# Transformer layer on one core: work of the first batch and of the gate moved between VectorE, ScalarE and GpSimd

## The diff under test

In the first batch the eight q biases and the rotation of k go from GpSimd to VectorE, while GpSimd keeps q's rotation; k's rotation takes its scratch from AO. The high parts of the first four turned halves are written by ScalarE straight from PSUM, ahead of its copy of the same bank, and VectorE subtracts. For all batches the gate's shift by the maximum and its last product are GpSimd's, with VectorE keeping maximum, sum and reciprocal; the steps of the gate's exp and of its sum are each one later.

```diff
@@ SyncE, turn_heads
-                sp.wait_ge(rope_done, 2 * ROPE_TILES * (b + 1))
+                sp.wait_ge(rope_done, ROPE_TILES * (2 * b + 1))
+                if b == 0:
+                    sp.wait_ge(k_turned, ROPE_TILES)
@@ GpSimd, rope(b)
-                for n, A in enumerate((QP[b % 2], KP)):
+                for n, A in enumerate((QP[b % 2], KP) if b else (QP[0],)):
@@ GpSimd
+            def shift_logits(b):
+                pool.wait_ge(top_ready, b + 1)
+                if b:
+                    pool.wait_ge(scored, b)
+                nc.gpsimd.tensor_tensor(shifted[:], LG[:], top[:].unsqueeze(2).to_broadcast([P, TT, E]),
+                                        ALU.subtract).then_inc(shifted_ready, 1)
+
+            def scores(b):
+                pool.wait_ge(total_ready, b + 1)
+                nc.gpsimd.tensor_tensor(SC[:, :, b * E:b * E + E], powers[:],
+                                        total[:].unsqueeze(2).to_broadcast([P, TT, E]), ALU.mult).then_inc(scored, 1)
...
-            for i in TILES:
-                bias_q(0, i)
-                if i == TILES[1]:
-                    rope(0)
+            rope(0)
...
+                if b and S == 52:
+                    shift_logits(b - 1)
+                if b and S == 57:
+                    scores(b - 1)
...
             scale(UNITS * B - 1)
+            shift_logits(B - 1)
+            scores(B - 1)
@@ VectorE
-            def shift_logits(b):
+            def top_logits(b):
                 dve.wait_ge(rot_done, done(("lg", b, 3)))
-                own.inc(nc.vector.reduce_max(top[:], LG[:], AX.X))
-                own.wait(dve)
-                nc.vector.tensor_tensor(shifted[:], LG[:], top[:].unsqueeze(2).to_broadcast([P, TT, E]),
-                                        ALU.subtract).then_inc(shifted_ready, 1)
-
-            def finish_gates(b):
+                if b:
+                    dve.wait_ge(shifted_ready, b)
+                nc.vector.reduce_max(top[:], LG[:], AX.X).then_inc(top_ready, 1)
+
+            def total_powers(b):
                 dve.wait_ge(powers_ready, b + 1)
+                if b:
+                    dve.wait_ge(scored, b)
                 own.inc(nc.vector.reduce_sum(total[:], powers[:], AX.X))
                 own.wait(dve)
-                own.inc(nc.vector.reciprocal(total[:], total[:]))
-                own.wait(dve)
-                own.inc(nc.vector.tensor_tensor(SC[:, :, b * E:b * E + E], powers[:],
-                                                total[:].unsqueeze(2).to_broadcast([P, TT, E]), ALU.mult))
+                nc.vector.reciprocal(total[:], total[:]).then_inc(total_ready, 1)
...
-            for item in HEAD[:4]:
-                split(item, XH, XL, xs_ready)
+            for n, (_, _, h, half) in enumerate(HEAD[:4]):
+                c = slice(512 * half, 512 * half + 512)
+                dve.wait_ge(first_high, n + 1)
+                dve.wait_ge(rot_done, done(HEAD[n]))
+                nc.vector.tensor_tensor(XL[:, h, c], XT[:, h, c], XH[:, h, c].bitcast(F32), ALU.subtract
+                                        ).then_inc(xs_ready, 1)
+
+            def first_bias(i):
+                dve.wait_ge(rot_done, done(("q", 0, i)))
+                nc.vector.tensor_tensor(QP[0][:, :, i, :, 0:HD], QS[TILES.index(i) % 2][:].rearrange("p (g j c) -> p g j c", j=4, c=HD),
+                                        b_q[:].rearrange("p (g j c) -> p g j c", j=4, c=HD), ALU.add).then_inc(q_biased, 1)
+
+            def first_rope_k():
+                dve.wait_ge(rot_done, done(("k", 0, 7)))
+                ...
+                for t in range(ROPE_TILES):
+                    a = KP[:, :, TT - ROPE_TILES + t, :, 0:HD]
+                    ...
+                    nc.vector.tensor_tensor(k1[:, t], a, over(cosb, 0, HD), ALU.mult)
+                    nc.vector.tensor_tensor(k2[:, t, :, :, 0:h], a[:, :, :, h:HD], over(sinb, 0, h), ALU.mult)
+                    own.inc(nc.vector.tensor_tensor(k2[:, t, :, :, h:HD], a[:, :, :, 0:h], over(sinb, h, HD), ALU.mult))
+                own.wait(dve)
+                for t in range(ROPE_TILES):
+                    a = KP[:, :, TT - ROPE_TILES + t, :, 0:HD]
+                    nc.vector.tensor_tensor(a, k1[:, t], k2[:, t], ALU.add).then_inc(k_turned, 1)
+
+            for i in TILES:
+                first_bias(i)
+                if i == TILES[1]:
+                    first_rope_k()
...
-                if prev and S == 52:
-                    shift_logits(b - 1)
-                if prev and S == 55:
-                    finish_gates(b - 1)
+                if prev and S == 52:
+                    top_logits(b - 1)
+                if prev and S == 56:
+                    total_powers(b - 1)
@@ ScalarE
+                    if kind == "xt" and b == 0:
+                        nc.scalar.copy(XH[:, h, 512 * half:512 * half + 512], R[:]).then_inc(first_high, 1)
                     out = nc.scalar.copy(XT[:, h, 512 * half:512 * half + 512], R[:])
...
-                if V >= STEPS and V % STEPS == 53:
+                if V >= STEPS and V % STEPS == 54:
                     gate_powers(V // STEPS - 1)
```

More of the change, by code:

```diff
@@ L226, in attention @@
         xs_ready = sem("xs_ready")
+        first_high = sem("first_high")
+        k_turned = sem("k_turned")
         as_ready = sem("as_ready")
@@ L244, in attention @@
         powers_ready = sem("powers_ready")
+        top_ready = sem("top_ready")
+        scored = sem("scored")
+        total_ready = sem("total_ready")
         dve_own = sem("dve_own")
@@ L359, in rope @@
                     own.wait(pool)
-                for n, A in enumerate((QP[b % 2], KP)):
+                for n, A in enumerate((QP[b % 2], KP) if b else (QP[0],)):
                     if n:
-                        pool.wait_ge(rope_done, ROPE_TILES * (2 * b + 1))
+                        pool.wait_ge(rope_done, ROPE_TILES * 2 * b)
                     h = HD // 2
@@ L441, in statistics @@
                 if part == 0:
-                    pool.wait_ge(rope_done, 2 * ROPE_TILES * max(b, 1))
+                    pool.wait_ge(rope_done, ROPE_TILES * (2 * max(b, 1) - 1))
                     pool.wait_ge(xa_in, 16 * (b + 1))
@@ L653, in _, with over @@
             nc.vector.tensor_tensor(WL[:], W_raw[:], WH[:].bitcast(F32), ALU.subtract).then_inc(wl_ready, 1)
-            for item in HEAD[:4]:
-                split(item, XH, XL, xs_ready)
+            for n, (_, _, h, half) in enumerate(HEAD[:4]):
[10 more added lines that the diff above has]
+                dve.wait_ge(rot_done, done(("k", 0, 7)))
+                h = HD // 2
+                k1, k2 = [AO[:].rearrange("p a c -> p (a c)").bitcast(BF16)[:, 512 * n:512 * n + 512].rearrange(
+                    "p (t g j c) -> p t g j c", t=ROPE_TILES, g=G, j=4) for n in range(2)]
+                for t in range(ROPE_TILES):
+                    a = KP[:, :, TT - ROPE_TILES + t, :, 0:HD]
+                    def over(c, lo, hi):
+                        return c[:, t, lo:hi].unsqueeze(1).unsqueeze(1).to_broadcast([P, G, 4, hi - lo])
+                    nc.vector.tensor_tensor(k1[:, t], a, over(cosb, 0, HD), ALU.mult)
[9 more added lines that the diff above has]
+                    first_rope_k()
             for V in range(-LEAD, LAST):
@@ L699, in _ @@
             normalise(1, B, XN2, XR, xn2_ready)
-            shift_logits(B - 1)
-            finish_gates(B - 1)
+            top_logits(B - 1)
+            total_powers(B - 1)
         @block.scalar
```

## What the kernel has to compute

```python
B, T, H, NH, HD = 8, 1024, 256, 16, 16
h = layernorm(x)
q, k, v = heads(h @ wq + bq), heads(h @ wk), heads(h @ wv + bv)
# in bfloat16; only the last 256 tokens of each sequence are turned
q_pat = q_pat * cos + rotate_half(q_pat) * sin
k_pat = k_pat * cos + rotate_half(k_pat) * sin
x = x + softmax(q @ k.T / sqrt(HD)) @ v @ wo + bo
h = layernorm(x)
scores = softmax(h @ gate_w.T)              # (8, 1024, 16)
topk_w, topk_idx = top_k(scores.T, 128)     # each expert takes 128 tokens of a batch
x = x + experts(h, topk_idx, topk_w) + shared_expert(h)
```

## Baseline

| | |
|---|---|
| time, median of 3 | 2329.29 us |
| profiled execution | 2329.34 us, span 2327.6 us |
| PE busy | 2177.5 us (94%) |
| DVE (VectorE) busy | 1858.8 us (80%) |
| ACT (ScalarE) busy | 1560.0 us (67%) |
| POOL (GpSimd) busy | 1060.1 us (46%) |
| DVE row maxima, line 604 | 2048 of 682 ns, 1281.1 us busy, 64.8 us idle before |
| ACT exponentials, line 718 | 2048 of 610 ns, 1118.4 us busy |

### Profiler output for the unedited kernel

The page is one execution under the profiler, slowest core; times in us unless marked ns, Lnnn a source line. Parts: engine busy times, 40 slices in busy tenths (PEclk is TensorE's granted clock), DMA queues, the critical chain, the costliest instruction groups (busy, mean ns, idle before and its releaser), DMA issues. The chain is left out here.

```text
span 2327.6 us, 42123 instructions
## 1 busy us (share of the span) xinstructions
PE 2177.5 (94%) x15502; PEld 1263.6 (54%) x15502; DVE 1858.8 (80%) x3103; ACT 1560.0 (67%) x3056; POOL 1060.1 (46%) x1561
## 2 busy tenths in 40 slices
PE   4899999999999999999999988799999999999996
PEld 3233333333333333333333323688888888888886
DVE  4899999999999999999999994677655555555553
ACT  2499999999999999998998987333333343343341
POOL 4442555554564465465452231000024666666663
PEclk8699999999999999999999999899999999999998
DMA  4002013112113122122112111523234445445442
GB/s 115 5 26 35 17 42 72 35 42 71 35 45 69 35 62 68 35 63 53 35 42 53 35 44 39 172 81 108 86 95 107 112 87 116 113 86 116 113 86 32
DMA packets 204836, 156.20 MB, mean 67 GB/s; under 512 B 110080, under 2 KB 185728, under 8 KB 204672
## 3 DMA queue, kind: packets, MB, share of 16 engines
q1 hardware_dynamic: 180096, 120.47, 18.3%
q0 software_dynamic: 24576, 33.57, 8.4%
HBM read 78.50 MB, written 50.33 MB: 55 GB/s over the span
## 5 line engine op out<-in xcount | busy, mean ns | idle before, releaser
L604 DVE TENSOR_REDUCE sb_MX<-ring 128x1 f32<-128x512 f32 x2048 | 1281.1, 682 | 64.8 <-PE ring L874 40.7
L718 ACT ACTIVATE sb_PR<-rot 128x512 f32<-128x512 f32 x2048 | 1118.4, 610 | 123.2 <-PE rot L885 107.9
L874 PE MATMUL ring<-sb_KT,sb_QT 32*128 32x512 bf16 x2048 | 503.9, 391 | 76.1 <-DVE sb_MX L604 62.9
L896 PE MATMUL pv<-sb_PR,sb_VA 128*32 128x512 f32 x4096 | 547.2, 606 | 2.6 <-ACT sb_OT L770 0.6
L874 PEld LDWEIGHTS ring<-sb_KT,sb_QT 32*128 32x128 bf16 x2048 | 122.1, 91 | 673.4 <-DVE sb_MX L604 620.1
L1228 ACT ACTIVATE ff_GL<-ff_gu 128x512 f32<-128x512 f32 x192 | 114.8, 598 | 513.7 <-PE ff_gu L63 511.4
L885 PE MATMUL rot<-sb_QT,sb_KT 32*128 32x512 bf16 x2048 | 405.5, 386 | 0.9
L61 PE MATMUL ff_gu<-ff_XH,ff_WH 128*128 128x512 f32 x768 | 300.4, 391 | 9.7 <-DVE ff_XL L1281 8.8
L62 PE MATMUL ff_gu<-ff_XL,ff_WH 128*128 128x512 f32 x768 | 300.1, 391 | 0.0
L63 PE MATMUL ff_gu<-ff_XH,ff_WL 128*128 128x512 f32 x768 | 299.6, 390 | 0.0
L1289 DVE TENSOR_TENSOR ff_HF<-ff_GL,ff_gu 128x512 f32<-128x512 f32 x192 | 131.3, 685 | 197.5 <-ACT ff_GL L1228 197.3
(11 more groups left out here) (154 smaller groups left out, 3055.2 us busy)
## 6 DMA issues: line engine op xcount, KB each, us to landing
sb_XA<-x SPq DMA_DIRECT2D x8, 1024.0 KB, 5.5
sb_XR<-x SPq DMA_DIRECT2D x8, 1024.0 KB, 5.4
out<-sb_XR SPq DMA_DIRECT2D x8, 1024.0 KB, 4.5
xn<-sb_XN SPq DMA_DIRECT2D x8, 1024.0 KB, 4.5
xn2T<-sb_XT SPq DMA_DIRECT2D x8, 1024.0 KB, 4.2
ff_XG<-xn2T SPq DMA_DIRECT2D x16, 512.0 KB, 5.4
ff_X<-out SPq DMA_DIRECT2D x16, 512.0 KB, 5.0
ff_W<-WgT SPq DMA_DIRECT2D x16, 512.0 KB, 4.3
```

Of the source, the lines that this page charges most:

```text
L604: nc.vector.reduce_max(MX[:, unit % 2, half, j, qt % 4:qt % 4 + 1], ring[m % RING][:], AX.X).then_inc(ring_done, 1)
L718: out = nc.scalar.activation(PR[V % P_STEPS][:, j, :], R[:], ACT.Exp, scale=0.25)
L874: nc.tensor.matmul(ring[m % RING][:], QT[g][r, P * qt:P * qt + P], KT[g][r, 512 * half:512 * half + 512], start=True, stop=True, tile_posi ...
L896: out = nc.tensor.matmul(pv_bank[head(j), :], VA[b % 2][:, kt, 4 * g + j, :], PR[V % P_STEPS][:, j, :], start=(kt == 0), stop=(kt == TT - 1))
```

## Measured

The edit hardly moved the run time (-0.41%).

The changed kernel takes 2321.11 us (median of 6, 2318.88 to 2325.04) against 2330.84 us before (6 runs, the first three among them): a ratio of 0.9959, interval 0.9948 to 0.9970, so 9.6 us less, between 7.0 and 12.1. The profiled execution of the changed kernel was its slowest: 2325.04 us, span 2323.0, TensorE's mean granted clock 0.976, where the other five had 0.978 to 0.980. Executions of one kernel differ in how long TensorE stays at half clock, which is why the trace is read here piece by piece, and not by its end.

A forecast was written before the change was run, and what follows sets the result against it. It took the chained making of heads before the first scores and VectorE's back-to-back reductions in attention as bounds; 7.2 + 2.5 - 0.4 = 9.3 us gained, so 2320 us, range 2313 to 2325.

The forecast's parts named there:

- The head: Work ahead of the first scores: 1.7 us plus 5.9 us, less 0.4 for handoffs, about 7.2 us gained.
- an earlier start: First projection starts about 1.7 us sooner, with ScalarE writing high parts while VectorE makes the weights' low parts.
- the stall: ScalarE's 5.95 us wait for GpSimd in the head should vanish with biases and k's rotation on VectorE.
- k's rotation on VectorE: In the head, eight products and sums, each at most 0.42 us, so under 3.4 us; q's stays on GpSimd.
- The half clock until the first exponentials: TensorE idles for the transposes as before, so half clock from there to the first exponentials stays and only slides.
- The gates among the reductions: Attention stage: six gates save VectorE some 0.7 us each, at most 4.2 us; 2.5 counted as TensorE is 95% busy.
- The tail: Last gate, just before the stage ends: two more handoffs through GpSimd, with slower sums, lose about 0.4 us.
- The way to the other side: Clock rises some 30 us later after the first exponentials, whole gain lost, 2331 us; within 0.2% given 0.09, slower 0.03.

## Afterwards

### Why the prediction was right

The main cause of the gain is in the first batch, before any scores. There ScalarE had stood 5.95 us for GpSimd, because the third of eight q biases was queued behind both rotations; with the eight biases moved to VectorE and nothing else (which changes their place in the order and their engine at once), the first head transpose came 5.7 us sooner (37.46 for 43.20 us) and the time fell from 2330.2 to 2324.7 us. With the whole change of the first batch and the gate left alone the kernel took 2322.9 us, 7 of the 9.6 us of the full change.

- **The head, forecast 7.2 us (1.7 from an earlier start and 5.9 from the stall, less 0.4 for handoffs); measured 8.8 at the first transpose and 8.4 where the reductions reach full pace.** Right in its mechanism. The earlier start was 1.85 us (20.80 for 22.65 us), and ScalarE's high parts alone brought the transpose 1.72 us forward. The stall of 5.95 us shrank to 0.89. The term that was missing is TensorE's clock: tiles came 1.28 us apart at half clock and 0.71 at full. By subtraction it gave 8.8 - 1.85 - (5.95 - 0.89) = 1.9 us. Of these 0.7 lie in the last eight tiles (ScalarE's copies from 37.65 to 42.74 us before, from 29.53 to 33.95 now): before, the clock fell again after the stall (granted clock 0.70 between 40 and 44 us). It did so in all three traced kernels that kept the stall and in none of the five where it was gone or under 1 us. Another 1.1 lie in the first eight tiles (24.30 to 31.33 us, now 22.30 to 28.27), where the clock rose after two tiles instead of four. That is at least in part luck: with only the biases moved, and TensorE starting at 22.66 us as before, the eighth copy came 1.06 us sooner too (30.27), and with the same first batch but the gate as before the rise came later and the transpose 0.67 us later (35.08).
- **k's rotation on VectorE "under 3.4 us", at most 0.42 us for each of its eight products and sums, beside q's on GpSimd.** It took 3.3 us as a whole, but the bound for each did not hold: beside GpSimd three of the products took 0.51, 0.69 and 0.71 us. It mattered little: with it put back on GpSimd the transpose came 1.06 us later, the last join of maxima 0.2 later, and the medians differed by 1.3 us, within their spread.
- **The half clock until the first exponentials only slides.** It did: full pace began at 89.47 us for 97.83, the granted clock 0.50 in between as before.
- **The gates among the reductions, forecast 2.5 us with 4.2 as the most; measured 3.4 to 3.6.** This is the term that was mis-sized most in the attention stage: VectorE sets the pace there, and I had given TensorE too much weight. With the gate alone moved the last join of maxima came 3.6 us sooner. Each of the first five gates saved 0.93 us and gave 0.31 back, when a later join of maxima ran 0.85 us instead of 0.17 beside a GpSimd instruction. In the time it can hardly be seen: with the gate alone moved the median was 2329.6 us against 2330.2, the executions spread over 9.6 us.
- **The tail, forecast 0.4 us lost; measured 0.31 for the handoffs of the last gate.** What I did not foresee is the clock there. In the profiled execution of the changed kernel TensorE was at half clock for some 3 us from 1430 us on and again from about 1441, through the gate's logits. From the last join to the experts' first load it took 59.06 us and not 54.10, so of 11.8 us won 6.9 were left, and in the experts' first products, where full clock came back 2.2 us later, 1.2 more were lost. The clock fell ahead of the last gate's handoffs, so they are not its cause; what is stays open. With only the last gate put back on VectorE the profiled execution kept full clock in the projections and the kernel took 2318.8 us, 2.3 less than the full change; the trace accounts for 0.65 us of that, and the rest is not shown to come from the gate's place.
- **The way to the other side, a later rise of the clock after the first exponentials,** didn't come about; the rise came 8 us earlier, with the work.

The sum of 9.3 us met the measured 9.6, and that is in part luck: head and attention stage together were taken 2 us too small (9.7 for 11.8 at the last join), and the clock in the tail, which cost the profiled execution some 6 us, was not in the sum. How much of that the other five executions lost, which took 2318.9 to 2321.4 us, was not traced.

### What to carry to other kernels

When an engine stands waiting for a buffer, look at what its releaser has queued ahead of the release: here moving eight short additions out from behind two rotations brought the first transpose 5.7 of the 8.8 us forward, and splitting the rotations themselves added 1 us there and 0.2 at the end of the stage. Compare kernels by marks in the trace (first transpose, last reduction, first load of the next block) when the difference is of the size of the clock's spread: the gate's 3.6 us were plain there and not in ten timed runs. A mark comes from one execution, though: two kernels with the same first batch had the first transpose 0.67 us apart. Where a step is moved to relieve an engine, its last instance can stay, if that engine is idle by then: here two handoffs more cost 0.31 us.

### What the runs showed of the hardware

- VectorE and GpSimd hold each other up. While k's rotation on VectorE ran beside q's on GpSimd, four 128x128 bf16 products took 0.22, 0.69, 0.42 and 0.71 us, and GpSimd's pair of sums, beside VectorE's biases, 1.75 us where it took 1.31. The same shows in the gate's product on VectorE, 0.54 to 0.56 us in five gates among the reductions and 0.29 in the tail, where GpSimd was idle, and in the join of 0.85 us that took 0.17 before. The Trainium skill, "SBUF — State Buffer", section "SBUF: two separate sides", states that a VectorE instruction with two inputs from SBUF and a GpSimd instruction that reads SBUF take one shared pair of ports for the whole instruction, and that the one that comes second blocks. The trace agrees: the slow join started at 404.77 us, while GpSimd's square ran (from 403.70), and ended at 405.62, right behind the square's end at 405.59. So part of what the gates gained is such waits, and moving work to GpSimd moved them to other instructions.
- TensorE's clock is not the same in every execution. In the tail the changed kernel's projections came 1.28 us apart at first, with only the last gate back on VectorE 0.71, with the same work ahead of them. Executions at a mean granted clock of 0.976 took 2325.0 us (the changed kernel) or 2333.5 to 2333.9 (the kernel before with only the gate moved), those at 0.978 to 0.981 took 2318.9 to 2321.4 and 2324.3 to 2328.4. What decides it was not tried.
- The record of the granted clock can miss a stretch. With the whole change of the first batch and the gate left alone it says 1.00 from 20 to 26 us, though the tiles came 1.28 us apart up to 25.01 us, as they do at half clock; with only the biases moved it is the same. So the rise in the first batch is read here from the spacing of ScalarE's copies, and a mean granted clock of 0.981, which both these executions have, is somewhat too high.
